# Between two transformer layers: attention projections first and in place, normalised rows and new X on ScalarE

## The chip, the cores and the metric

The kernel runs on one core of a Trainium2 chip. Its engines are TensorE (PE, matmuls and transposes, results in PSUM), VectorE (DVE), ScalarE (ACT), GpSimd (POOL) and SyncE (SP, which here only issues DMAs). Each has its own instruction stream; they meet through semaphores. The metric is the device time of one execution in microseconds, as the median of several runs.

## The reference

Two layers over X of 4 x 1024 tokens with 128 features. Each adds an attention and a mixture of eight experts (two are chosen per token) to the residual, both computed from the normalised rows:

```
x  = L0_attn_x                       # 4 x 1024 x 128
xn = layernorm(x)
x  = x + attn0(xn) + ffn0(xn)        # attn0: 16 heads, then @ Wo0; ffn0: top 2 of 8 experts
xn = layernorm(x)
x  = x + attn1(xn) + ffn1(xn)        # attn1: one head of 128
# ffn1(xn) = xn + ...: it normalises xn once more (ln_g, ln_b), runs abel, gate and experts
# on that, and adds its own input as residual
```

The stage that is edited lies between the layers. It finishes layer 0 (attention output @ Wo0, plus the two chosen experts' rows with their shares), normalises the sum, normalises it a second time, and makes what layer 1 starts from: q, k and v of all tokens (v with Wo1 already multiplied in), the second normalised rows and their transpose XMT, the gate logits, and the new residual X = x + xn.

## The kernel before

The 4096 tokens are 32 blocks of 128, eight tiles of four blocks (512 tokens). `X`, `XN` and `ATT` hold all blocks in SBUF, tokens on partitions. A `phase()` is a stage: it opens its tiles and semaphores, each engine gets a function with its own order of instructions, and at the end all engines meet at a barrier. Nothing schedules: the order on each engine is the order in which it is written.

The phase at hand (lines 1532 to 1757) comes right after the experts of layer 0, whose last result rows are still being sent to `y_rows` by GpSimd when it starts (`send_late_results`, L1570, line L1223 in the profile). SyncE waits for those sends and then loads each tile's expert rows, two DMAs a tile, into `picked` (L674). Per tile t:

- TensorE transposes the attention output (`turn_attention`, L1583), ScalarE copies it to `att_t` (L1654), TensorE multiplies by Wo0 (`project`, L1591). Banks 0 and 1 of PSUM serve this for every tile.
- VectorE, `add_up`: projection plus X into a scratch tile `x1`, one of three (L1707), and eight multiply-adds of the experts' rows (L1715).
- VectorE, `measure`: mean and variance (L1721, L1724). ScalarE, `roots`: two square roots (L1662, L1663), the second for the second normalisation, whose deviation follows from the same variance.
- VectorE, `scale`: reciprocal (L1730), four instructions for the normalised rows `xn`, four for the second ones, `XN` (both L1738).
- GpSimd adds `x1` and `xn` into X (L1573).
- TensorE transposes both kinds of rows (L1600, L1606), ScalarE copies them to `xn_t` and `XMT` (L1670, L1672), TensorE makes q, k (L1614), v (L1620) and the gate products (L1627), ScalarE copies q, k, v out (L1681), and VectorE adds the gate bias (L1745).

VectorE's order is: add up tile 0, then for each t measure t, add up t + 1, scale t, logits of t - 1. TensorE and ScalarE keep attention work two tiles ahead, woven between the products.

## Time and profile before

| | us |
|---|---|
| median of 3 runs | 1218.63 (1217.99 to 1223.62) |
| the profiled execution | 1214.54, its span 1212.8 |
| mean granted clock of TensorE over it | 0.932 of full speed |
| busy in the span: TensorE, VectorE, ScalarE, GpSimd | 1034.8, 812.9, 682.9, 335.6 |
| VectorE busy from 787.9 to 875.1, the phase at hand | 62.09 of 87.2 |

The page divides the span into 40 slices of 30.3 us and gives each engine's busy share in tenths; the phase at hand lies in the slices of the 27th to the 29th digit:

```profile
PE   4774799999999999999879999947888878999865
DVE  2654888889989898888238888558754333334167
DMA  3585363334222422230426666150043344444051
```

In these lines 9 is a slice that is busy to 90% or more. Where VectorE has a high digit and TensorE one too, the shares alone don't tell which of the two waits; the timeline of one round does. In timelines a row is a run of like instructions: start, time to the end of the last, engine, line, operation, tiles, count, and in brackets the idle time ahead of it and what ended that. "PE L1591" means line 1591 of the kernel.

### The profile page before, as it was taken

The page shows a single profiled execution, that of the slowest core. Times are in us where ns is not written, and L with a number is a line of the kernel's source. Part 1 is how long each engine was busy: PE and PEld are TensorE (multiplying, and loading weights), DVE is VectorE, ACT ScalarE, POOL GpSimd, SP SyncE. Part 2 cuts the span into 40 slices and gives each one's busy share as a digit, 9 for nine tenths or more (in the row PEclk, how much of TensorE's full clock was granted, in tenths as well). Part 3 has the DMA queues.
Part 4 walks back from the last instruction along what each step waited for, and adds up shares of the span by engine and source line. Part 5 has one row for each costly group of instructions (what it writes and reads, how often), then busy time and mean ns, then how long its engine had stood idle before and what let it go on. Part 6 is the DMA issues. An engine that isn't in the chain of part 4 may idle for free. (4 is left out here: it accounts for less than half of the span.)

```text
span 1212.8 us, 26125 instructions
## 1 busy us (share of the span) xinstructions
PE 1034.8 (85%) x8696; PEld 674.6 (56%) x8696; DVE 812.9 (67%) x2404; ACT 682.9 (56%) x1180; POOL 335.6 (28%) x444
## 2 busy tenths in 40 slices
PE   4774799999999999999879999947888878999865
PEld 3544133333333333333359999835566658999622
DVE  2654888889989898888238888558754333334167
ACT  0551046666666666666868888625434448777421
POOL 3001137740000000000004555521136723666600
PEclk9977578999999999999989999969889998999979
DMA  3585363334222422230426666150043344444051
GB/s 98 177 271 173 108 201 109 107 88 119 53 53 52 118 53 57 58 108 2 126 67 196 198 200 197 62 142 1 29 118 103 90 101 147 147 150 148 27 156 52
DMA packets 155476, 135.30 MB, mean 112 GB/s; under 512 B 27155, under 2 KB 136060, under 8 KB 155354
## 3 DMA queue, kind: packets, MB, share of 16 engines
q1 hardware_dynamic: 142164, 103.89, 30.5%
q0 software_dynamic: 11680, 29.36, 7.3%
q8 instruction: 68, 1.11, 0.4%
q10 hardware_dynamic: 1510, 0.49, 0.2%
q14 instruction: 54, 0.44, 0.1%
HBM read 82.74 MB, written 47.94 MB: 108 GB/s over the span
## 5 line engine op out<-in xcount | busy, mean ns | idle before, releaser
L1091 ACT ACTIVATE probs<-ps 128x1024 f32<-128x1024 f32 (+3 forms) x384 | 290.7, 813 | 189.8 <-PE ps L1000 133.1
L1118 DVE CUSTOM_DVE_ANT_0 masked<-ps,strip_q 128x384 bf16<-128x384 f32 (+3 forms) x512 | 233.3, 485 | 25.2 <-PE ps L963 20.7
L963 PE MATMUL ps<-ks,qs 48*128 48x512 bf16 (+3 forms) x768 | 228.6, 347 | 17.3 <-DVE maxima L1121 5.9
L1223 POOL DMA_INDIRECT y_rows<-y,places x156 | 156.7, 1004 | 137.2 <-DVE y L1255 94.1
L1121 DVE TENSOR_REDUCE maxima<-ps 128x1 f32<-128x512 f32 x256 | 176.2, 688 | 23.8 <-PE ps L963 20.7
L1016 PE MATMUL ps<-probs,vs 128*32 128x256 f32 (+3 forms) x2048 | 178.9, 425 | 0.3 <-ACT o_sb L1081 0.3
L963 PEld LDWEIGHTS ps<-ks,qs 48*128 48x128 bf16 x768 | 63.8, 94 | 186.7 <-DVE maxima L1118 50.6
L990 PE MATMUL ps<-qs,ks 51*128 51x512 bf16 (+3 forms) x768 | 153.8, 334 | 9.6 <-ACT probs L1091 7.7
L665 POOL DMA_INDIRECT x_slots<-XN,slot_of x128 | 125.2, 978 | 59.4 <-issue 37.8
L653 POOL DMA_DIRECT2D x_slots<-blank x6 | 9.1, 1543 | 275.5 <-PE ps L1016 135.2
L2050 ACT ACTIVATE hid<-ps,vec 128x256 f32<-128x256 f32 x156 | 59.2, 492 | 28.2 <-PE ps L1207 28.1
L2014 PE MATMUL ps<-ATT,hid 128*128 x624 | 73.1, 275 | 1.3 <-DVE y L1255 1.0
L1000 PE MATMUL ps<-half_mask_k,half_ident 64*128 64x128 bf16 x512 | 73.4, 216 | 0.0
L2014 PEld LDWEIGHTS ps<-ATT,hid 128*128 128x128 f32 x624 | 71.3, 192 | 1.8 <-issue 1.8
L1016 PEld LDWEIGHTS ps<-probs,vs 128*32 128x32 f32 x2048 | 41.4, 108 | 50.3 <-issue 40.7
L996 PE MATMUL ps<-half_mask_k,half_ident 64*128 64x64 bf16 x512 | 69.0, 192 | 0.0
L990 PEld LDWEIGHTS ps<-qs,ks 51*128 51x128 bf16 x768 | 44.7, 94 | 35.5 <-ACT probs L1091 23.3
L1207 PE MATMUL ps<-z_parts,wg_parts 128*128 128x256 f32 x468 | 60.9, 286 | 1.7 <-issue 1.7
L1207 PE MATMUL ps<-xt_parts,u_parts 128*128 128x256 f32 x468 | 61.9, 289 | 0.0
L1207 PE MATMUL ps<-xt_parts,w_parts 128*128 128x256 f32 x468 | 61.8, 290 | 0.0
L2079 DVE TENSOR_TENSOR xt_parts<-xt,xt_parts 128x512 fp32r<-128x512 f32 (+1 forms) x20 | 13.6, 679 | 71.0 <-ACT xt_parts L2043 70.9
L1207 PEld LDWEIGHTS ps<-xt_parts,w_parts 128*128 128x128 f32 x468 | 59.7, 198 | 0.2 <-DVE z L1468 0.2
(244 smaller groups left out, 1793.9 us busy)
## 6 DMA issues: line engine op xcount, KB each, us to landing
x_slots<-blank POOLq DMA_DIRECT2D x6, 1872.0 KB, 11.9
w<-in_L_ffn_w_dram SPq DMA_DIRECT2D x86, 128.0 KB, 2.7
wg<-in_L_ffn_wg_dram SPq DMA_DIRECT2D x39, 256.0 KB
picked<-in_L_ffn_w_dram SPq DMA_DIRECT2D x39, 256.0 KB
v_padded<-vpad SPq DMA_DIRECT2D x8, 1024.0 KB, 5.1
vs<-v_padded SPq DMA_DIRECT2D x16, 512.0 KB
picked<-y_rows SPq DMA_DIRECT2D x32, 256.0 KB, 5.1
qk_parts<-parts SPq DMA_DIRECT2D x48, 128.0 KB
```

The costliest lines, as they stand in the source:

```text
L665: pool.indirect_dma_start(x_slots[layer], bass.IndirectOffsetOnAxis(ap=slot_of[:, k, n:n + 1], axis=0), XN[:, n, :], None, bounds_check=NG ...
L963: pe.matmul(ps[:, bank, 0:w], qs[g][rows, a, qb * P:(qb + 1) * P], ks[g][rows, a, kt * TILE:kt * TILE + w], start=True, stop=True).then_in ...
L990: m = pe.matmul(banks[p][:, 0:TILE - skip], ks[g][rows, pair, kb * P:(kb + 1) * P], qs[g][rows, pair, qt * TILE + skip:(qt + 1) * TILE], s ...
L996: pe.matmul(banks[p][:, 0:HALF], half_ident[half, HALF:3 * HALF], half_mask_k[half, HALF:P], start=False, stop=False)
L1000: m = pe.matmul(banks[p][:, 0:P], half_ident[half, 0:P], half_mask_k[half], start=False, stop=True)
L1016: m = pe.matmul(ps[32 * h:32 * (h + 1), 6, lo:hi], vs[g][:, kb, 32 * h:32 * (h + 1)], probs[:, s % 2, 2 * (h % 2) + h // 2, lo - skip:hi - ...
L1091: act.activation(probs[:, s % 2, 2 * pair:2 * pair + 2, 0:w], ps[:, 2 + 2 * (k % 2):4 + 2 * (k % 2), 0:w], ACT.Exp)\
L1118: dve.tensor_tensor_reduce(masked[:, BANKS.index(bank), 0:w], ps[:, bank, 0:w], strip_q[:, TILE - w:], 1.0, NEG, ALU.add, ALU.max, accum_o ...
L1121: dve.tensor_reduce(dst, ps[:, bank, 0:w], AX.X, ALU.max).then_inc(bank_free, 1)
L1207: m = pe.matmul(out, a[:, i], b[:, j], start=start and n == 0, stop=stop and n == 2)
L1223: pool.indirect_dma_start(y_rows[layer], bass.IndirectOffsetOnAxis(ap=places[:, s % PLACES, j:j + 1], axis=0), y[:, s % 2, j, :], None, bo ...
L2014: m = pe.matmul(ps[:, 6, j * P:(j + 1) * P], hid[:, s % 2, f, j * P:(j + 1) * P], u2[:, bass.ds(expert[s, j // 2], 1), f, :].squeeze(1), s ...
```

## The change

- The scratch tile `x1` goes. Projections are added into X in place, and all eight of them come first, ahead of any expert rows (`add_own`); transposes and projections alternate between two pairs of PSUM banks. The experts' rows are added into X as well (`add_experts`).
- VectorE makes two small factors a tile (128x4): `offset` = -mean x rstd and `gain` = rstd + 1. From them ScalarE makes the normalised rows, xn = rstd x X + offset (`normalize`), and the new residual, X = gain x X + offset (`update`), four instructions of 128x128 each, where VectorE made `xn` and GpSimd the new X.
- GpSimd has no work in the rounds any more.
- VectorE's round is: scale t, measure t + 1, add experts of t + 2, values and logits of t - 1. ScalarE takes the roots of t + 1 in the round of t.
- The copy of v moves from ScalarE to VectorE (`take_values`). q, k and v of a tile are announced together.

The core of the diff (the semaphores' names and the tile allocations are left out):

```diff
 def _(pool):
     pool.memset(eps_twice[:], EPS * EPS).then_inc(eps_set, 1)
     send_late_results(pool, 0, sends0)
-    for t in range(NTILE):
-        pool.wait_ge(xn_ready, t + 1)
-        pool.tensor_tensor(X[:, blocks_of(t), :], x1[:, t % 3], xn[:, t % 2], ALU.add)\
-            .then_inc(x_added, 1)
-    pool.wait_ge(x_added, NTILE)
...
     def turn_attention(t):
-        if t > 0:
-            pe.wait_ge(att_out, t)
+        if t > 1:
+            pe.wait_ge(att_out, t - 1)
         for j in range(QT):
-            m = pe.transpose(ps[:, 0, j * P:(j + 1) * P], ATT[:, t * QT + j, :], ident[:])
+            m = pe.transpose(ps[:, 2 * (t % 2), j * P:(j + 1) * P], ATT[:, t * QT + j, :], ident[:])
         m.then_inc(att_turned, 1)
 
     def project(t):
         pe.wait_ge(att_out, t + 1)
-        if t > 0:
-            pe.wait_ge(x1_out, t)
+        if t > 1:
+            pe.wait_ge(own_added, t - 1)
         for j in range(QT):
-            m = pe.matmul(ps[:, 1, j * P:(j + 1) * P], att_t[:, t % 2, j * P:(j + 1) * P], W["wo0"][:],
-                          start=True, stop=True)
+            m = pe.matmul(ps[:, 2 * (t % 2) + 1, j * P:(j + 1) * P], att_t[:, t % 2, j * P:(j + 1) * P],
+                          W["wo0"][:], start=True, stop=True)
         m.then_inc(wo_ready, 1)
 
     def turn_norms(t):
         pe.wait_ge(xn_ready, t + 1)
-        if t > 0:
+        if t == 0:
+            pe.wait_ge(own_added, NTILE)
+        else:
             pe.wait_ge(xn_out, t)
...
     def products(t):
         pe.wait_ge(xn_out, t + 1)
-        for bank, w, ready, out_of in ((5, W["wq1"], q_ready, q_out), (6, W["wk1"], k_ready, k_out)):
-            if t > 0:
-                pe.wait_ge(out_of, t)
-            pe.matmul(ps[:, bank, :], w[:], xn_t[:, t % 2], start=True, stop=True).then_inc(ready, 1)
         if t > 0:
+            pe.wait_ge(qkv_out, t)
             pe.wait_ge(v_out, t)
         else:
             pe.wait_ge(wvo_out, 2)
+        pe.matmul(ps[:, 5, :], W["wq1"][:], xn_t[:, t % 2], start=True, stop=True)
+        pe.matmul(ps[:, 6, :], W["wk1"][:], xn_t[:, t % 2], start=True, stop=True)
         for j in range(QT):
             m = pe.matmul(ps[:, 7, j * P:(j + 1) * P], xn_t[:, t % 2, j * P:(j + 1) * P], wvo[:],
                           start=True, stop=True)
-        m.then_inc(v_ready, 1)
+        m.then_inc(qkv_ready, 1)
...
     turn_attention(0)
-    project(0)
+    for t in range(NTILE):
+        if t + 1 < NTILE:
+            turn_attention(t + 1)
+        project(t)
     pe.transpose(ps[:, 7, 0:P], W["wv1"][:], ident[:]).then_inc(wvo_ready, 1)
-    turn_attention(1)
-    project(1)
     pe.wait_ge(wvo_out, 1)
     pe.matmul(ps[:, 7, 0:D], wv_t[:], W["wo1"][:], start=True, stop=True).then_inc(wvo_ready, 1)
-    for t in range(NTILE + 1):
-        if t + 2 < NTILE:
-            turn_attention(t + 2)
-        if t > 0:
-            turn_norms(t - 1)
-        if t + 2 < NTILE:
-            project(t + 2)
-        if t > 0:
-            products(t - 1)
+    for t in range(NTILE):
+        turn_norms(t)
+        products(t)
...
+    def normalize(t):
+        act.wait_ge(factors_ready, t + 1)
+        if t > 1:
+            act.wait_ge(xn_turned, t - 1)
+        for j in range(QT):
+            m = act.activation(xn[:, t % 2, j, :], X[:, t * QT + j, :], ACT.Identity,
+                               scale=rstd[:, t % 2, 0, j:j + 1], bias=offset[:, t % 2, j:j + 1])
+        m.then_inc(xn_ready, 1)
+
+    def update(t):
+        act.wait_ge(xm_ready, t + 1)
+        for j in range(QT):
+            m = act.activation(X[:, t * QT + j, :], X[:, t * QT + j, :], ACT.Identity,
+                               scale=gain[:, t % 2, j:j + 1], bias=offset[:, t % 2, j:j + 1])
+        m.then_inc(x_updated, 1)
...
     def take_products(t):
-        for dst, src, ready, out_of in (
-                (q_all[:, cols_of(t)], ps[:, 5, :], q_ready, q_out),
-                (k_all[:, cols_of(t)], ps[:, 6, :], k_ready, k_out),
-                (v_all[:, blocks_of(t), :], ps[:, 7, :].rearrange("p (j d) -> p j d", j=QT), v_ready, v_out)):
-            act.wait_ge(ready, t + 1)
-            act.activation(dst, src, ACT.Copy).then_inc(out_of, 1)
+        act.wait_ge(qkv_ready, t + 1)
+        act.activation(q_all[:, cols_of(t)], ps[:, 5, :], ACT.Copy)
+        act.activation(k_all[:, cols_of(t)], ps[:, 6, :], ACT.Copy).then_inc(qkv_out, 1)
 
     act.wait_ge(eps_set, 1)
-    take_attention(0)
+    for t in range(NTILE):
+        take_attention(t)
     take_weights(0, wv_t)
-    take_attention(1)
     take_weights(1, wvo)
-    for t in range(NTILE + 1):
-        if t + 2 < NTILE:
-            take_attention(t + 2)
-        if t > 0:
-            take_norms(t - 1)
-        if t < NTILE:
-            roots(t)
+    roots(0)
+    for t in range(NTILE):
+        normalize(t)
+        update(t)
+        if t + 1 < NTILE:
+            roots(t + 1)
         if t > 0:
             take_products(t - 1)
+        take_norms(t)
+    take_products(NTILE - 1)
...
-    def add_up(t):
-        own = x1[:, t % 3]
+    def add_own(t):
         dve.wait_ge(wo_ready, t + 1)
-        if t > 2:
-            dve.wait_ge(x_added, t - 2)
-        sums.mark(dve.tensor_tensor(own, ps[:, 1, :].rearrange("p (j d) -> p j d", j=QT),
-                                    X[:, blocks_of(t), :], ALU.add))
-        sums.settle()
-        dve.sem_inc(x1_out, 1)
+        dve.tensor_tensor(X[:, blocks_of(t), :],
+                          ps[:, 2 * (t % 2) + 1, :].rearrange("p (j d) -> p j d", j=QT),
+                          X[:, blocks_of(t), :], ALU.add).then_inc(own_added, 1)
+
+    def add_experts(t):
+        dve.wait_ge(own_added, t + 1)
         dve.wait_ge(rows_loaded[t], 32)
         for k in range(2):
             for j in range(QT):
                 n = t * QT + j
-                sums.mark(dve.scalar_tensor_tensor(own[:, j, :], picked[:, k, n, :], share[:, k, n:n + 1],
-                                                   own[:, j, :], ALU.mult, ALU.add))
+                sums.mark(dve.scalar_tensor_tensor(X[:, n, :], picked[:, k, n, :], share[:, k, n:n + 1],
+                                                   X[:, n, :], ALU.mult, ALU.add))
             sums.settle()
 
     def measure(t):
         for j in range(QT):
-            norms.mark(dve.bn_stats(stats[:, t % 2, j, :], x1[:, t % 3, j, :]))
+            norms.mark(dve.bn_stats(stats[:, t % 2, j, :], X[:, t * QT + j, :]))
...
     def scale(t):
         dve.wait_ge(dev_ready, t + 1)
+        if t > 1:
+            dve.wait_ge(x_updated, t - 1)
         norms.mark(dve.reciprocal(rstd[:, t % 2], dev[:, t % 2]))
         norms.settle()
-        if t > 1:
-            dve.wait_ge(xn_turned, t - 1)
-            dve.wait_ge(x_added, t - 1)
-        for norm, ready in ((0, xn_ready), (1, xm_ready)):
-            for j in range(QT):
-                dst = XN[:, t * QT + j, 0:D] if norm else xn[:, t % 2, j, :]
-                norms.mark(dve.tensor_scalar(dst, x1[:, t % 3, j, :], moments[:, t % 2, j, 0:1],
-                                             rstd[:, t % 2, norm, j:j + 1], ALU.subtract, ALU.mult))
-            norms.settle()
-            dve.sem_inc(ready, 1)
+        norms.mark(dve.scalar_tensor_tensor(offset[:, t % 2], moments[:, t % 2, :, 0], -1.0,
+                                            rstd[:, t % 2, 0], ALU.mult, ALU.mult))
+        norms.mark(dve.tensor_scalar(gain[:, t % 2], rstd[:, t % 2, 0], 1.0, None, ALU.add))
+        norms.settle()
+        dve.sem_inc(factors_ready, 1)
+        for j in range(QT):
+            norms.mark(dve.tensor_scalar(XN[:, t * QT + j, 0:D], X[:, t * QT + j, :],
+                                         moments[:, t % 2, j, 0:1], rstd[:, t % 2, 1, j:j + 1],
+                                         ALU.subtract, ALU.mult))
+        norms.settle()
+        dve.sem_inc(xm_ready, 1)
...
-    add_up(0)
     for t in range(NTILE):
-        measure(t)
+        add_own(t)
+    def take_values(t):
+        dve.wait_ge(qkv_ready, t + 1)
+        dve.tensor_copy(v_all[:, blocks_of(t), :], ps[:, 7, :].rearrange("p (j d) -> p j d", j=QT))\
+            .then_inc(v_out, 1)
+
+    add_experts(0)
+    measure(0)
+    add_experts(1)
+    for t in range(NTILE):
+        scale(t)
         if t + 1 < NTILE:
-            add_up(t + 1)
-        scale(t)
+            measure(t + 1)
+        if t + 2 < NTILE:
+            add_experts(t + 2)
         if t > 0:
+            take_values(t - 1)
             gate_logits(t - 1)
+    take_values(NTILE - 1)
     gate_logits(NTILE - 1)
```

The order of VectorE's instructions. Before, one round is (`x1b` is the scratch tile, `xnb` the normalised rows):

```order
L1721 BN_STATS stats<-x1b 128x6 x4
L1724 BN_AGGR moments<-stats 128x2 x4
L1707 TENSOR_TENSOR x1b<-ps,X 128x512
L1715 SCALAR_TENSOR_TENSOR x1b<-picked,share,x1b 128x128 x8
L1730 RECIPROCAL rstd<-dev 128x8
L1738 TENSOR_SCALAR xnb<-x1b,moments,rstd 128x128 x4
L1738 TENSOR_SCALAR XN<-x1b,moments,rstd 128x128 x4
L1745 TENSOR_TENSOR logits<-ps,gb 128x32
```

The add of the projection and both kinds of normalised rows are in it. In the changed kernel a round of VectorE is:

```order
L1736 RECIPROCAL rstd<-dev 128x8
L1738 SCALAR_TENSOR_TENSOR offset<-moments,rstd 128x4
L1740 TENSOR_SCALAR gain<-rstd 128x4
L1744 TENSOR_SCALAR XN<-X,moments,rstd 128x128 x4
L1725 BN_STATS stats<-X 128x6 x4
L1728 BN_AGGR moments<-stats 128x2 x4
L1719 SCALAR_TENSOR_TENSOR X<-picked,share,X 128x128 x8
L1760 COPY v_all<-ps 128x512
L1752 TENSOR_TENSOR logits<-ps,gb 128x32
```

One add of 128x512 and four instructions of 128x128 have left it; two of 128x4 and a copy of 128x512 are new. ScalarE's round before, with the attention copy of a later tile in it:

```order
L1654 ACTIVATE att_t<-ps 128x512
L1670 ACTIVATE xn_t<-ps 128x512
L1672 ACTIVATE XMT<-ps,vecs 128x512
L1662 ACTIVATE dev<-moments,eps 128x4
L1663 ACTIVATE dev<-moments,eps_twice 128x4
L1681 ACTIVATE q_all<-ps 128x512
L1681 ACTIVATE k_all<-ps 128x512
L1681 ACTIVATE v_all<-ps 128x512
```

And in the changed kernel:

```order
L1662 ACTIVATE xnb<-X,offset,rstd 128x128 x4
L1669 ACTIVATE X<-X,offset,gain 128x128 x4
L1653 ACTIVATE dev<-moments,eps 128x4
L1654 ACTIVATE dev<-moments,eps_twice 128x4
L1684 ACTIVATE q_all<-ps 128x512
L1685 ACTIVATE k_all<-ps 128x512
L1677 ACTIVATE xn_t<-ps 128x512
L1679 ACTIVATE XMT<-ps,vecs 128x512
```

Eight instructions of 128x128 have come, two copies of 128x512 have left, and the roots now stand ahead of the copies of q and k, those ahead of `xn_t`. TensorE at the stage's start, as a piece of the difference (- before, + changed; `ident` marks a transpose, `wo` a projection):

```order
-L1583 MATMUL ps<-ident,ATT 128x128 x4
-L1591 MATMUL ps<-wo,att_t 128x128 x4
-L1633 MATMUL ps<-ident,wv 128x128
-L1583 MATMUL ps<-ident,ATT 128x128 x4
-L1591 MATMUL ps<-wo,att_t 128x128 x4
-L1637 MATMUL ps<-wo,wv_t 128x128
```
```order
+L1578 MATMUL ps<-ident,ATT 128x128 x8
+L1586 MATMUL ps<-wo,att_t 128x128 x4
+L1578 MATMUL ps<-ident,ATT 128x128 x4
+L1586 MATMUL ps<-wo,att_t 128x128 x4
+L1578 MATMUL ps<-ident,ATT 128x128 x4
+L1586 MATMUL ps<-wo,att_t 128x128 x4
```

The alternation goes on to the eighth tile, and the products of the normalised rows follow it with nothing of the attention between them.

## Rows read from the trace of the kernel before

**Rows 1.** Timeline, VectorE, stage start: start, us, engine, line, operation, count, [idle before].

```profile
790.53 0.69 DVE L1707 TENSOR_TENSOR x1b<-ps,X 128x512 f32<-128x512 f32 x1 [3.46 <-PE ps L1591]
800.84 2.31 DVE L1715 SCALAR_TENSOR_TENSOR x1b<-picked,share,x1b 128x128 f32<-128x128 f32 x8 [9.62 <-DMA picked<-y_rows]
...
807.81 0.20 DVE L1730 RECIPROCAL rstd<-dev 128x8 f32<-128x8 f32 x1
```

**Rows 2.** Timeline of VectorE, one round from `measure` to the next.

```profile
821.40 0.86 DVE L1721 BATCH_NORM_STATS2 stats<-x1b 128x6 f32<-128x128 f32 x4
822.29 0.38 DVE L1724 BATCH_NORM_AGGREGATE moments<-stats 128x2 f32<-128x6 f32 x4
822.90 0.69 DVE L1707 TENSOR_TENSOR x1b<-ps,X 128x512 f32<-128x512 f32 x1 [0.22 <-DVE moments L1724]
823.74 2.31 DVE L1715 SCALAR_TENSOR_TENSOR x1b<-picked,share,x1b 128x128 f32<-128x128 f32 x8 [0.15 <-DVE x1b L1707]
826.09 0.20 DVE L1730 RECIPROCAL rstd<-dev 128x8 f32<-128x8 f32 x1
826.33 1.11 DVE L1738 TENSOR_SCALAR xnb<-x1b,moments,rstd 128x128 f32<-128x128 f32 x4
827.60 2.10 DVE L1738 TENSOR_SCALAR XN<-x1b,moments,rstd 128x128 f32<-128x128 f32 x4 [0.16 <-DVE xnb L1738]
...
829.95 0.86 DVE L1721 BATCH_NORM_STATS2 stats<-x1b 128x6 f32<-128x128 f32 x4
```

**Rows 3.** Timeline of VectorE, last tile and end of the stage.

```profile
866.76 0.20 DVE L1730 RECIPROCAL rstd<-dev 128x8 f32<-128x8 f32 x1 [0.92 <-ACT dev L1663]
...
874.84 0.19 DVE L1745 TENSOR_TENSOR logits<-ps,gb 128x32 f32<-128x32 f32 x1 [4.14 <-PE ps L1627]
```

**Rows 4.** Windows: busy us (and instructions) of each engine; PEclk; DMA share; GB/s.

```profile
829.95:838.72 8.77, 6.89 (x35) 4.62 (x36) 7.73 (x28) 3.06 (x6) 1.26 (x1) 0.81 0.00 0
...
856.02:864.56 8.54, 5.25 (x33) 3.72 (x31) 7.74 (x28) 4.02 (x8) 1.27 (x1) 0.97 0.00 0
```

**Rows 5.** Timeline of TensorE: projections at the start, first q products, later q products.

```profile
789.34 1.16 PE L1591 MATMUL ps<-wo,att_t 128*128 128x128 f32 x8 [0.75 <-ACT att_t L1654]
...
790.44 0.60 PE L1583 MATMUL ps<-ident,ATT 128*128 128x128 f32 x4
...
815.74 1.91 PE L1614 MATMUL ps<-xn_t,wq 128*128 128x512 f32 x2
...
824.76 1.02 PE L1614 MATMUL ps<-xn_t,wq 128*128 128x512 f32 x2
```

**Rows 6.** Timeline of SyncE: the loads of the expert rows.

```profile
797.30 12.56 SPq L674 DMA_DIRECT2D picked<-y_rows  x16
```

**Rows 7.** The page's DMA issues: KB each, median us to landing.

```profile
picked<-y_rows SPq DMA_DIRECT2D x32, 256.0 KB, 5.1
```

**Rows 8.** Timeline of GpSimd: the update of X in that round.

```profile
827.58 1.27 POOL L1573 TENSOR_TENSOR X<-x1b,xnb 128x512 f32<-128x512 f32 x1 [8.64 <-DVEq L1741]
```

**Rows 9.** Timeline of all engines in the first stage, the same kind of contact.

```profile
26.91 3.51 POOL L420 MEMSET vpad<- 128x4096 f32 x1 [17.67 <-POOLq L196]
...
29.08 2.00 DVE L65 TENSOR_SCALAR xn<-X,moments,rstd 128x128 f32<-128x128 f32 x4
```

**Rows 10.** Groups of instructions by form: count | busy us, mean ns | idle before.

```profile
L1672 ACT ACTIVATE XMT<-ps,vecs 128x512 f32<-128x512 f32 x8 | 6.2, 778 | 5.0 <-PE ps L1606 4.9
...
L1900 ACT ACTIVATE p_t<-ps 128x128 f32<-128x128 f32 x8 | 2.2, 272 | 0.0
...
L2246 DVE COPY non<-ps 128x512 f32<-128x512 f32 x8 | 5.5, 691 | 6.4 <-PE ps L2173 5.1 <-DVE mixed L2257 1.1
```

**Rows 11.** Timeline of ScalarE, four instructions back to back.

```profile
822.27 0.59 ACT L1670 ACTIVATE xn_t<-ps 128x512 f32<-128x512 f32 x1
822.75 0.78 ACT L1672 ACTIVATE XMT<-ps,vecs 128x512 f32<-128x512 f32 x1
823.41 0.30 ACT L1662 ACTIVATE dev<-moments,eps 128x4 f32<-128x4 f32 x1
```

20 lines of the change are left out of this document (10 added, 10 removed).

## The prediction, made before the changed kernel ran

> **What bounds the kernel now.** The chain of waits on the page is spread so thin that it names no stage, so I went to the stage that is edited. The timeline of VectorE shows where the stage lies: the first projection is added at 790.53, and after a wait of 9.62 us for the expert rows the first expert sum starts at 800.84 [rows 1]; the last gate logits start at 874.84 and last 0.19 [rows 3]. The next stage starts only when every engine is through. Between them VectorE goes round eight times. In one of its rounds [rows 2] the starts are 8.55 us apart, and the gaps in it are 0.15 to 0.23 us, the settling of one result before the next instruction reads it. The windows of two such rounds say the same: VectorE 7.73 busy of 8.77 and 7.74 of 8.54, ScalarE 3.06 and 4.02, GpSimd 1.26, TensorE 6.89 at a granted clock of 0.81 and, in the round that holds no attention work, 5.25 at 0.97 [rows 4]. So VectorE sets the round. From the reciprocal of tile 0 (807.81) to that of tile 7 (866.76) is 58.95 us for seven rounds, mean 8.4 with the shorter first and last; from there to the end are 875.03 - 866.76 = 8.3 [rows 1, 3]. What the change is worth is read from these two stretches and from the start.
>
> **The start.** All eight transposes, projections and own adds now stand ahead of the first expert sum. TensorE needs about 1.0 for a projection (0.99 once the weight transpose between 789.34 and 790.44 is taken off) and some 0.5 for four transposes (0.60 with its overlap) [rows 5], 1.5 a tile. ScalarE's copy (0.6) and the add (0.69) lie beside the next tile's transposes and projection, as both have two banks. Eight tiles from 789.3 end at 800.8, and the last add at 801.6, 0.8 behind the landing of the rows. Of that wait of 9.62 us, then, nearly all is filled, and VectorE is 0.8 late. It gets that back before the reciprocal of tile 0, since tile 1's own add (0.84 from start to start) [rows 2] no longer stands there: 807.8 as before. The expert rows of later tiles are asked for up to 13 us earlier than VectorE used them, so I looked at their arrival: 16 loads are issued from 797.30 over 12.56 us [rows 6] and land 5.1 us later [rows 7]. Tile 2's second load is the sixth, issued by 802.0 and landed by about 807; it is now wanted at 811. Later tiles have more room. Cost of the start: 0. Bounds: -0.8 where the projections keep ahead of the rows, and +10 where TensorE runs them at 1.2 GHz (the q products take 1.91 at that level and 1.02 at 2.4 GHz [rows 5], so 1.5 a tile becomes 2.8). Before the change it had just come from dense work there, and its rows are the fast ones, so I take 0.
>
> **VectorE's round.** Removed from it, all by the timeline of a round [rows 2]: the own add, 0.84 from start to start; the first normalised rows, 826.33 to 827.60, 1.27; and the slow part of the second ones. Four of these take 2.10 us, though four of the same operation on the same operands take 1.11 just ahead. The difference is 0.99, and GpSimd's update of X starts at 827.58, 0.02 ahead of them [rows 8]. The first stage shows the same contact: a memset on GpSimd from 26.91 on for 3.51 us, and four instructions of the same kind at 29.08 take 2.00 [rows 9]. With nothing left on GpSimd I take 1.11 (bounds 1.11 and 2.10). Removed together 0.84 + 1.27 + 0.99 = 3.10.
>
> Added: the two small instructions for offset and gain on 128x4 with one settling. The reciprocal on 128x8 takes 0.20 and 0.24 to the next start; two such, overlapping, and a gap of 0.15 make 0.45 (bounds 0.3 and 0.6). And the copy of the values out of PSUM, 0.69 by the row of the same form, `non` [rows 10], 0.70 with its issue. Added 1.15, so 1.95 less a round: the full rounds, 8.54 to 8.77 [rows 4], 8.64 in the middle, become 6.7.
>
> Seven rounds then: the first has no values and logits (6.7 - 0.85 = 5.85), five are full (33.5), the one behind them has no expert sum, which is 2.35 from start to start (6.7 - 2.35 = 4.35). Sum 43.7 against 58.95: **-15.25 us**.
>
> **Does ScalarE keep up?** It takes over eight 128x128 instructions a tile, with scale and bias from a vector each, reading SBUF. No such row is there. From below: a plain 128x128 copy, 0.272. From above: XMT, of the same function with both vectors but four times as wide, 0.778 [rows 10]. XMT stands 0.18 above the plain copies of its width (0.59) [rows 11]; 0.272 + 0.18 = 0.45 is what I take. Back to back an instruction starts some 0.11 before the last has ended (822.27 to 822.75 for 0.59, 822.75 to 823.41 for 0.78) [rows 11], so 0.34 apiece; I use 0.38, since the input is now in SBUF. Groups of four: 1.5 each. ScalarE's round: rows for the transposes 1.5, new X 1.5, roots 0.45, the q and k copies 2 x 0.48, xn_t and XMT 0.48 + 0.66: 5.6 us, under 6.7. Where in the round it lies matters too. Counted from the reciprocal, the factors come at 0.7; normalising ends at 2.3, new X at 3.8, and the next roots (the moments are there at 3.5) at 4.3, while VectorE wants them at 6.7. xn_t is out at 5.9. Then there is one new wait: the products of a tile overwrite the bank from which the values of the last one are copied, and that copy is VectorE's now, from 5.8 to 6.5. So the products start at 6.5, not 5.9, and three at 0.9 (1.02 with its overlap) [rows 5] have q, k and v out at 9.2, which is 2.5 into the next round; ScalarE asks for them at 4.3 there and VectorE at 5.8. Behind that wait in TensorE's queue stand the gate products and the next transposes, done by 4.5 of the next round and wanted by ScalarE at 5.3. Each handover has 0.8 to 3 us of room at 2.4 GHz.
>
> **The tail.** At the end there is no VectorE work to hide behind. ScalarE is in the round before until 2.0 behind the last reciprocal (its own 6.35 less 4.35). Then normalising 1.5, new X 1.5, the q and k copies of tile 6, 1.0, and xn_t 0.6: 6.6. TensorE's products of one tile are the 5.25 of a round [rows 4] less two transposes of 0.60, 4.05 with overlaps counted twice, say 3.8; logits 0.2: 10.6 us against 8.3, **+2.3**.
>
> **TensorE's clock.** It was at 0.81 in one round and at 0.97 in another [rows 4]; 0.81 over 8.77 us is (1 - 0.81) / 0.5 x 8.77 = 3.3 us at 1.2 GHz, which costs 1.7 of TensorE time, and the handovers above have 0.8 to 3, so it is made up within a round or two. The first two rounds follow an idle stretch of 8 us and will be at 1.2 GHz, as they were before. I take **+1.0** for what the two or three such stretches leak through, bounds 0 and 3.
>
> **Sum.** -15.25 + 2.3 + 1.0 = -12 us. The profiled execution took 1214.54 (span 1212.8), so 1202.5 for such a one. It stands 4.1 under the median of the runs shown, 1218.63, which is what is compared: **1206.6 us**, 1.0% faster.
>
> **Rivals.** *ScalarE sets the round.* At the upper bound, 0.66 apiece, it needs 5.3 + 2.55 = 7.9 a round and 2.2 more at the end: 55.3 + 12.8 against 58.95 + 8.3, no gain, 1219. It decides from 0.52 apiece on. For it: eight short instructions where two long ones would do, and no row for them; against: the width of XMT makes most of its price. 0.07. The Trainium skill (VectorE: DVE Perf Modes, the TRN2 errata) speaks for it: VectorE and ScalarE instructions that read SBUF pay a fixed extra latency each, so many small ones are dear, and it advises 512 elements or more. By the estimate from ScalarE: Activation LUTs, What ACT_TABLE_LOAD costs (186 ns, 93 for each vector operand, 0.833 an element, 93 overlapped) one costs 0.39 here and the round 5.7, so by that rule too VectorE stays the bound; no run here shows it yet.
>
> *The second normalised rows stay at 2.10*, because it is not GpSimd that slows them: 8 x 0.99 = 7.9 given back, 1214.5. Against: the two contacts with GpSimd [rows 8, 9]. 0.04.
>
> *The adds hold up GpSimd's last sends*, so that the expert rows land late: seven more adds of 0.69 fall there, at most +4.8, 1211.4. Against: the add at 790.53 took 0.69 beside the sends [rows 1], as at 822.90 without them. 0.03.
>
> *TensorE stays at 1.2 GHz* (the slower side). With the projections gone from the rounds it has 5.25 of work in 6.7 and a gap in each. At 1.2 GHz this is 5.25 x 1.91 / 1.02 = 9.8 a round, and TensorE becomes the bound: 7 x 9.8 - 43.7 = +24.9, and 3.3 in the tail: 1206.6 - 1.0 + 28.2 = 1234. It decides from a mean round of 8.2 us on, when about half of each round is at that level. For it: the clock fell to 0.81 in a round with more work than it will have. Against: at 1.2 GHz TensorE would be busy without a gap, and in the trace it came back to 2.4 GHz out of such a stretch (q products 1.91 at 815.74, 1.02 at 824.76) [rows 5]. 0.05. The Trainium skill (TensorE: Matmul & The Clock Gate, HAM oscillation) has the rule: idle stretches between bursts throttle the array again, so that every burst starts slow. By it each round would begin at 1.2 GHz, which is this rival; the round at 0.97 with 5.25 busy [rows 4] disagrees.
>
> **Chances and range.** Forecast, within some 3 us, 0.81; the rivals 0.07, 0.04, 0.03 and 0.05. The range takes in the bounds of the small unknowns (-2, +3), the runs' own spread of some 3 us, and the two cheaper rivals: 1200.5 to 1214. A measurement here tells 0.5%, 6.1 us, from no change, so 1212.5 is the border. Faster: the forecast and the sends, 0.84; within: 0.12, of which are the ScalarE and the slow-rows cases; slower 0.04.
>
> **What would show it.** In the changed profile: own adds done by 801.6 and the first expert sum right behind; reciprocals 6.7 apart; XN in four of about 0.34; ScalarE's 128x128 at 0.45 and its round under VectorE's; the granted clock 0.8 or more in the rounds; stage end near 863. It is wrong if the reciprocals are over 8 apart, with VectorE waiting for dev, or for qkv behind TensorE at 0.5.

## The result, and the profile after

| | before | changed |
|---|---|---|
| median of the timed runs, us | 1221.12 (1217.99 to 1229.21) | 1205.68 (1201.46 to 1208.5) |
| ratio | | 0.9891, 95% interval 0.9854 to 0.9927 |
| the profiled execution, its span | 1214.54, 1212.8 | 1201.46, 1199.4 |
| mean granted clock | 0.932 | 0.936 |

The changed kernel is 1.1% faster; the forecast was 1206.6 us. To see where the time went I cut VectorE's timeline at the same four places in both profiles: from the end of the last bias add of layer 0 (L1255), which stands just ahead of the stage, to the reciprocal of tile 0 (start); from there to that of tile 7 (rounds); and to the end of the last logits (tail). All later comparisons use these cuts.

| us | start | rounds | tail | stage | behind the stage |
|---|---|---|---|---|---|
| before | 20.75 | 58.95 | 8.27 | 87.97 | 337.77 |
| changed | 20.57 | 42.63 | 10.54 | 73.74 | 339.82 |
| difference | -0.18 | -16.32 | +2.27 | -14.23 | +2.05 |
| predicted | 0 | -15.25 | +2.3 | -12 (with +1.0 for the clock) | 0 |

Ahead of the stage 1.2 us went as well (785.84 against 787.06), in code that is the same.

VectorE's timeline of the changed kernel: the start, one round, and the end of the stage (a row is start, time, engine, line, operation and tiles, count, and the idle time ahead with what ended it):

```profile
789.31 0.69 DVE L1709 TENSOR_TENSOR X<-ps,X 128x512 f32<-128x512 f32 x1 [3.47 <-PE ps L1586]
...
798.24 0.69 DVE L1709 TENSOR_TENSOR X<-ps,X 128x512 f32<-128x512 f32 x1 [0.26 <-PE ps L1586]
800.20 2.31 DVE L1719 SCALAR_TENSOR_TENSOR X<-picked,share,X 128x128 f32<-128x128 f32 x8 [1.26 <-DMA picked<-y_rows]
...
818.98 0.19 DVE L1736 RECIPROCAL rstd<-dev 128x8 f32<-128x8 f32 x1
819.20 0.17 DVE L1738 SCALAR_TENSOR_TENSOR offset<-moments,rstd 128x4 f32<-128x4 f32 x1
819.28 0.16 DVE L1740 TENSOR_SCALAR gain<-rstd 128x4 f32<-128x4 f32 x1
819.59 1.12 DVE L1744 TENSOR_SCALAR XN<-X,moments,rstd 128x128 f32<-128x128 f32 x4
820.86 0.87 DVE L1725 BATCH_NORM_STATS2 stats<-X 128x6 f32<-128x128 f32 x4
821.76 0.38 DVE L1728 BATCH_NORM_AGGREGATE moments<-stats 128x2 f32<-128x6 f32 x4
822.36 2.31 DVE L1719 SCALAR_TENSOR_TENSOR X<-picked,share,X 128x128 f32<-128x128 f32 x8 [0.22 <-DVE moments L1728]
824.71 0.69 DVE L1760 COPY v_all<-ps 128x512 f32<-128x512 f32 x1
825.32 0.18 DVE L1752 TENSOR_TENSOR logits<-ps,gb 128x32 f32<-128x32 f32 x1
825.42 0.19 DVE L1736 RECIPROCAL rstd<-dev 128x8 f32<-128x8 f32 x1
...
849.04 0.20 DVE L1736 RECIPROCAL rstd<-dev 128x8 f32<-128x8 f32 x1 [0.19 <-ACT dev L1654]
...
853.41 0.69 DVE L1760 COPY v_all<-ps 128x512 f32<-128x512 f32 x1 [2.63 <-PE ps L1616]
...
858.60 0.69 DVE L1760 COPY v_all<-ps 128x512 f32<-128x512 f32 x1 [4.20 <-PE ps L1616]
859.39 0.19 DVE L1752 TENSOR_TENSOR logits<-ps,gb 128x32 f32<-128x32 f32 x1
```

What [rows 1] showed as one wait of 9.62 us is filled by adds. They come 1.33 us apart, the last one sooner, and are through at 798.93. The rows land 1.26 later and end the wait, so the loads and not the projections still set the start. Further down, the round from 818.98 to 825.42 is 6.44 us (8.55 in [rows 2]). Four `XN` take 1.12 where they took 2.10, and the longest gap is the settling of the moments, 0.22, so VectorE still sets the round. The seven rounds are 6.11, 6.46, 6.44, 6.44, 6.44, 6.45 and 4.29 long; before they were 8.38, 9.90, 8.56, 8.75, 8.55, 8.75 and 6.06. Behind the last reciprocal the picture turns over: VectorE idles 2.63 and 4.20 us for TensorE's products.

The 9.90 is no round that VectorE sets. VectorE's timeline of the kernel before has this in it:

```profile
821.29 0.19 DVE L1745 TENSOR_TENSOR logits<-ps,gb 128x32 f32<-128x32 f32 x1 [1.50 <-PE ps L1627]
```

VectorE waited 1.50 us for the gate products, as TensorE had run at half the clock since 805.5 (the q products at 815.74 [rows 5]); in the two rounds of 8.75 it waited 0.35 and 0.36 for them in the same way. Against rounds of 8.55 these waits come to 1.75 us of the 16.32 gained.

ScalarE's timeline of the changed kernel, in the same round and in the tail:

```profile
819.54 1.65 ACT L1662 ACTIVATE xnb<-X,offset,rstd 128x128 f32<-128x128 f32 x4 [0.78 <-DVEq L1742]
...
822.63 0.28 ACT L1653 ACTIVATE dev<-moments,eps 128x4 f32<-128x4 f32 x1
...
855.03 0.60 ACT L1677 ACTIVATE xn_t<-ps 128x512 f32<-128x512 f32 x1
```

Its eight short instructions take 3.09 from 819.54 to the first root, 0.39 apiece, and ahead of them it idles 0.78 us, for VectorE's factors. TensorE's timeline, the q products of three rounds:

```profile
819.11 1.10 PE L1613 MATMUL ps<-xn_t,wq 128*128 128x512 f32 x2 [1.58 <-DVE v_all L1760]
...
825.55 2.05 PE L1613 MATMUL ps<-xn_t,wq 128*128 128x512 f32 x2 [1.88 <-DVE v_all L1760]
...
831.99 1.10 PE L1613 MATMUL ps<-xn_t,wq 128*128 128x512 f32 x2 [0.41 <-DVE v_all L1760]
```

TensorE waits 1.58 and 1.88 for the copy of the last tile's values: the new wait, and nobody is behind it in need. The second pair of products ran at half the clock (2.05 against 1.10), and behind it the wait is down to 0.41. This is what the slow stretch did to the rounds. The windows of three rounds (columns: length, then busy of PE, PEld, DVE, ACT, POOL, granted clock, DMA):

```profile
819.30:825.75 6.45, 4.57 (x29) 3.41 (x29) 5.80 (x27) 5.67 (x14) 0.00 (x0) 0.95 0.00 0
825.75:832.19 6.44, 6.03 (x29) 4.03 (x30) 5.79 (x27) 5.66 (x14) 0.00 (x0) 0.79 0.01 4
832.19:838.63 6.44, 4.57 (x29) 3.40 (x29) 5.78 (x27) 5.90 (x15) 0.00 (x0) 1.00 0.00 1
```

TensorE has 4.57 us of work at full clock and 6.03 in the round at 0.79, and the round is 6.44 either way. The 1.46 come out of TensorE's wait for VectorE (1.88, then 0.41), so here the slow stretch costs nothing.

Behind the stage 2.05 us are lost in code that did not change. They sit in the last 27 us of the program (windows of before, then of the changed kernel):

```profile
1185.80:1212.80 27.00, 14.91 (x53) 6.76 (x51) 19.51 (x45) 4.54 (x7) 0.00 (x0) 0.93 0.17 54
```

```profile
1172.40:1199.40 27.00, 15.06 (x46) 6.89 (x46) 17.91 (x39) 4.45 (x7) 0.00 (x0) 0.83 0.16 49
```

The clock is 0.93 in one and 0.83 in the other, and the same 27 us hold 45 instructions of VectorE or 39. I come back to this under the last run.

### The profile page after: what moved, and what is told of

The parts are those of the page before. It is cut to its first block and busy times, and to the rows that moved or that the text cites. A ratio compares the mean times of both kernels' runs of the same rounds, so it can differ in the third digit from the quotient of the medians.

```text
span 1199.4 us, 26166 instructions
## 1 busy us (share of the span) xinstructions
PE 1027.8 (86%) x8696; PEld 670.6 (56%) x8696; DVE 803.7 (67%) x2396; ACT 700.9 (58%) x1236; POOL 325.6 (27%) x436
## 3 DMA queue, kind: packets, MB, share of 16 engines
q8 instruction: 68, 1.11, 0.4%
## 5 line engine op out<-in xcount | busy, mean ns | idle before, releaser
L963 PE MATMUL ps<-ks,qs 48*128 48x512 bf16 (+3 forms) x768 | 228.7, 347 | 17.5 <-DVE maxima L1118 6.0
```

What stands on the lines that cost most here:

```text
L963: pe.matmul(ps[:, bank, 0:w], qs[g][rows, a, qb * P:(qb + 1) * P], ks[g][rows, a, kt * TILE:kt * TILE + w], start=True, stop=True).then_in ...
```

## Experiments

The forecast was borne out, so the question was whether for its reasons. One run takes GpSimd's add out of the kernel before, three take back one part of the change each, two shift work between engines, two load one engine each, one joins what the others point to and one repeats the changed kernel. Each was also timed against before on the same chip; but executions of one kernel lie up to 17 us apart (1202.0 to 1219.3 in the last run), so for the mechanism I read the stage, and the times stand in a table at the end.

**GpSimd's add taken out of the kernel before.**

```diff
-                for t in range(NTILE):
-                    pool.wait_ge(xn_ready, t + 1)
-                    pool.tensor_tensor(X[:, blocks_of(t), :], x1[:, t % 3], xn[:, t % 2], ALU.add)\
-                        .then_inc(x_added, 1)
...
```

The waits for these adds go as well. The kernel leaves out the update of layer 1's residual.

> The kernel before, with GpSimd's adds of x1 and xn left out, so the residual of layer 1 is not updated; nothing else. Theory (GpSimd's add holds up the first of the four second normalised rows): the four go from 2.10 to 1.11 us, VectorE's round from 8.64 to 7.65, seven rounds and the last tile save 7.9, so the stage from the first own add to the last logits goes from 84.5 to about 76.6 and the kernel is 7 to 8 us faster than before. Rival (these four are slow by themselves): they stay at 2.10 and the time at that of before.

The stage took 80.48, 7.49 less than before. VectorE's timeline of this kernel, where [rows 2] had 2.10:

```profile
833.62 0.20 DVE L1723 RECIPROCAL rstd<-dev 128x8 f32<-128x8 f32 x1
833.86 1.11 DVE L1730 TENSOR_SCALAR xnb<-x1b,moments,rstd 128x128 f32<-128x128 f32 x4
835.13 1.11 DVE L1730 TENSOR_SCALAR XN<-x1b,moments,rstd 128x128 f32<-128x128 f32 x4 [0.15 <-DVE xnb L1730]
...
841.10 0.20 DVE L1723 RECIPROCAL rstd<-dev 128x8 f32<-128x8 f32 x1
```

Both kinds of rows take 1.11 and the round is 7.48. So it was GpSimd that held up the second ones, and half of what the change gains in the stage is to have nothing on GpSimd at that moment. In the trace of the kernel before it is the first of the four that is long: 1.334 us where the others take 0.336, and it ends at 828.93, just behind GpSimd's add (828.85). The Trainium skill (SBUF — State Buffer, Who interferes with whom) has the mechanism: VectorE and GpSimd share a pair of SBUF ports, which one of them holds for a whole instruction. That the first instruction ends with GpSimd's add agrees with it. The timed ratio, 0.9987 (0.9955 to 1.0019), does not show these 7.5 us: they would be 0.9938, outside its interval. The table at the end takes this up.

**Projections back in the rounds** (three ahead, the other five one a round, each with its copy on ScalarE and its add on VectorE; one pair of banks). Only TensorE's part of the edit is shown.

```diff
-                for t in range(NTILE):
-                    turn_norms(t)
-                    products(t)
+                for t in range(NTILE):
+                    if t + 3 < NTILE:
+                        turn_attention(t + 3)
+                    turn_norms(t)
+                    if t + 3 < NTILE:
+                        project(t + 3)
+                    products(t)
```

> The changed kernel with only three projections ahead and those of tiles 3 to 7 back in the rounds of tiles 0 to 4, each with its add on VectorE. Theory (VectorE's own instructions set the round): five rounds become 0.6 to 0.85 longer, 7.1 to 7.3, the others stay; 3 to 4 us slower than the changed kernel. Rival (the start is worth more than its adds, since TensorE has 1.5 more in each round and falls behind at 1.2 GHz): rounds over 8, 8 us or more slower. Second rival (the wait for the rows hid nothing): no difference.

Stage 78.98, +5.24 over the changed kernel: between the two expectations. VectorE's timeline:

```profile
826.90 0.69 DVE L1711 TENSOR_TENSOR X<-ps,X 128x512 f32<-128x512 f32 x1 [0.52 <-PE ps L1586]
827.51 0.68 DVE L1762 COPY v_all<-ps 128x512 f32<-128x512 f32 x1
```

An own add costs 0.61 from start to start, the lower of my two figures, and waiting on top, 1.13 for the first and 0.35 to 0.52 for the others: the projection stands in TensorE's queue behind the transposes and is ready too late. The five rounds with such an add are 5.5 us longer together, 1.1 each. The start was 20.46, the same: the five adds ahead of the rows cost nothing there, so the whole of an add and its wait is gained by moving it.

**First normalised rows back on VectorE.**

```diff
-                    dve.sem_inc(factors_ready, 1)
+                    if t > 1:
+                        dve.wait_ge(xn_turned, t - 1)
+                    for j in range(QT):
+                        norms.mark(dve.tensor_scalar(xn[:, t % 2, j, :], X[:, t * QT + j, :],
+                                                     moments[:, t % 2, j, 0:1], rstd[:, t % 2, 0, j:j + 1],
+                                                     ALU.subtract, ALU.mult))
+                    norms.settle()
+                    dve.sem_inc(xn_ready, 1)
...
```

ScalarE's `normalize` goes.

> The changed kernel with the four normalised rows of a tile back on VectorE (ScalarE still makes new X, and GpSimd is idle). Theory (VectorE sets the round): 1.27 more in each of seven rounds, 6.45 to 7.7, so 8.9 in the rounds; at the end ScalarE's 1.55 for them goes and VectorE's 1.27 come, so 8 to 9 us slower than the changed kernel. Rival (ScalarE is nearly as late, and giving it less lets the round shrink elsewhere): less than 4 us slower.

Rounds of 7.59, +1.14 each, the first and the last +0.9, and a stage of 80.71, +6.97 where the theory had 8 to 9: its mechanism, with a smaller size. The four instructions cost 1.27 from start to start, but 0.11 of it fills the time in which the factors settled: `XN` began 0.31 behind `gain` with nothing in between (819.28 to 819.59 above), and `xnb` starts 0.20 behind it. The tail is 0.47 shorter, as ScalarE is freer there.

**Values back on ScalarE.**

```diff
-                    act.activation(k_all[:, cols_of(t)], ps[:, 6, :], ACT.Copy).then_inc(qkv_out, 1)
+                    act.activation(k_all[:, cols_of(t)], ps[:, 6, :], ACT.Copy)
+                    act.activation(v_all[:, blocks_of(t), :], ps[:, 7, :].rearrange("p (j d) -> p j d", j=QT), ACT.Copy)\
+                        .then_inc(qkv_out, 1)
...
```

VectorE's copy and TensorE's wait for it go.

> The changed kernel with the copy of v back on ScalarE. By instructions VectorE's round falls from 6.45 to 5.84 and ScalarE's rises from 5.56 to 6.04, so ScalarE should set it. Theory: round 6.05, six of them save 0.4 each, 2.4 us, and the tail, where ScalarE makes one copy more twice, gives back 0.5 to 1: 1.5 to 2 us faster than the changed kernel. Rival A (VectorE still sets it): round 5.85, 3.6 us faster. Rival B (the longer chain on ScalarE makes TensorE's products late): round 6.5 or more, no gain.

VectorE's rounds fell to 5.84 (one took 6.20: 0.35 more idle ahead of its expert sums, from a cause that the trace does not show), and yet the stage gained only 0.83 (72.91). VectorE's timeline has one long gap, at the last round:

```profile
849.54 0.19 DVE L1737 RECIPROCAL rstd<-dev 128x8 f32<-128x8 f32 x1
...
855.50 0.19 DVE L1753 TENSOR_TENSOR logits<-ps,gb 128x32 f32<-128x32 f32 x1 [2.81 <-PE ps L1622]
```

ScalarE's has none until then, round after round (`xnb` of one tile 6.02 or 6.03 behind that of the last; with the values it is the longer round of the two), and its second root for the last reciprocal ends at 854.29:

```profile
844.65 1.69 ACT L1661 ACTIVATE xnb<-X,offset,rstd 128x128 f32<-128x128 f32 x4
...
850.67 1.71 ACT L1661 ACTIVATE xnb<-X,offset,rstd 128x128 f32<-128x128 f32 x4
...
853.94 0.35 ACT L1653 ACTIVATE dev<-moments,eps_twice 128x4 f32<-128x4 f32 x1
```

TensorE's timeline, the q products whose round the gap lies in:

```profile
850.23 2.08 PE L1612 MATMUL ps<-xn_t,wq 128*128 128x512 f32 x2 [1.45 <-ACT xn_t L1676]
```

VectorE goes ahead by 0.18 a round, within the slack of the handovers, until there is nothing left to be ahead of: the last round takes 6.07 instead of 4.29. The five rounds ahead gain 2.65 together, the last gives back 1.78, and the tail, with one more copy in ScalarE's chain, 0.22. Two things are in the 1.78. ScalarE's root alone would have let the last reciprocal start at about 854.3, in a round of 4.8: some 0.5 us are what ScalarE gives back. The other 1.3 are TensorE's clock: its products ran at half of it in that round (2.08 for q, 1.13 a round earlier), and VectorE waited for the gate products behind them. Both figures are my estimates from these rows. So ScalarE is behind VectorE here, as the theory had it, but this run does not show the whole price of it; the run with ScalarE loaded does.

**New X back on GpSimd**, behind both kinds of rows, in place.

```diff
+                for t in range(NTILE):
+                    pool.wait_ge(xm_ready, t + 1)
+                    pool.wait_ge(xn_ready, t + 1)
+                    pool.tensor_tensor(X[:, blocks_of(t), :], X[:, blocks_of(t), :], xn[:, t % 2], ALU.add)\
+                        .then_inc(x_updated, 1)
...
```

ScalarE's `update` goes, and its `normalize` waits for GpSimd.

> The changed kernel with the new X made by GpSimd again (X + xn in place, 1.27 us a tile, once both kinds of rows are out), so four ScalarE instructions a tile less. Theory (VectorE's instructions set the round, ScalarE only the tail; GpSimd now falls beside statistics and expert sums): rounds stay at 6.45, sum 42.6, the tail shrinks by ScalarE's 1.54 and what it had piled up, 10.5 to about 8.5; stage 73.7 to 72. Rival (GpSimd's add holds up whatever VectorE does beside it, as it did the second rows): 1 to 1.3 more in each round, stage 79 to 81.

Stage 72.79, 0.95 less. GpSimd's timeline:

```profile
823.93 1.27 POOL L1574 TENSOR_TENSOR X<-X,xnb 128x512 f32<-128x512 f32 x1 [5.20 <-ACT xnb L1669]
```

and VectorE's, beside it:

```profile
823.46 0.87 DVE L1724 BATCH_NORM_STATS2 stats<-X 128x6 f32<-128x128 f32 x4
824.36 0.38 DVE L1727 BATCH_NORM_AGGREGATE moments<-stats 128x2 f32<-128x6 f32 x4
824.97 2.34 DVE L1718 SCALAR_TENSOR_TENSOR X<-picked,share,X 128x128 f32<-128x128 f32 x8 [0.22 <-DVE moments L1727]
```

GpSimd does the same 1.27 us of work and costs VectorE 0.03 here, 0.11 at most in a round: it lies beside the statistics (0.87 and 0.38, as with GpSimd idle), and only its last 0.23 beside the sums. The sums are not free of it, as the ninth run shows. What matters is not that GpSimd works but beside which instruction. So for the new X ScalarE was not needed, only another moment. I had expected 2 us from the tail, 0.57 came, and 0.3 of the gain is in the start, which the edit does not touch.

**Both: new X on GpSimd, values on ScalarE** (the two edits above).

> New X on GpSimd as in the run before this, and the copy of v on ScalarE. ScalarE's round is then 5.56 - 1.54 + 0.48 = 4.5, VectorE's 5.84. Theory: full rounds of 5.84, and no pile on ScalarE that the last round pays, so reciprocal 0 to 7 in 5.5 + 5 x 5.84 + 3.9 = 38.6, tail 9, stage 68, 5 to 6 us under the changed kernel's 73.7. Rival (contact with GpSimd): rounds of 6.8 to 7.1, stage 75 or more.

Stage 71.57, more than expected. Rounds of 5.86 (one of 6.19, with the same 0.35 of idle as above), but the last took 5.35 and the tail 10.15. TensorE's timeline, the products of two tiles:

```profile
846.30 1.62 PE L1618 MATMUL ps<-xn_t,wq 128*128 128x512 f32 x2 [1.59 <-ACT xn_t L1676]
847.72 1.91 PE L1619 MATMUL ps<-xn_t,wk 128*128 128x512 f32 x2
...
853.01 1.13 PE L1618 MATMUL ps<-xn_t,wq 128*128 128x512 f32 x2 [0.43 <-ACT xn_t L1676]
...
858.04 1.13 PE L1618 MATMUL ps<-xn_t,wq 128*128 128x512 f32 x2 [0.43 <-ACT xn_t L1676]
```

The first pair ran at half the clock (1.91 for two k products, 1.02 at full) where nothing could hide it: in the last round VectorE has no expert sums left and waited 2.08 us for the gate products. The same round took 3.77 in the ninth run, where the clock was full, so the slow stretch cost some 1.5 us here. After it two tiles start 5.03 apart: at the end of the stage each goes through TensorE and ScalarE in turn, whatever VectorE does.

**ScalarE loaded** with four more 128x128 instructions a round.

```diff
+                    for j in range(4):
+                        act.activation(extra[:, j, :], X[:, t * QT + j, :], ACT.Identity,
+                                       scale=gain[:, t % 2, j:j + 1], bias=offset[:, t % 2, j:j + 1])
```

> The changed kernel with four more ScalarE instructions of 128x128 a tile, of the same kind, into a scratch tile ahead of new X: ScalarE's round from 5.56 to 7.1. Theory (a round is the longer of the two streams; a shortfall is hidden until VectorE has used up its lead of about 2 us, then paid): the first two or three rounds stay near 6.45, later ones go to 7.1, and the tail has 1.54 more; stage 73.7 to 78 or 80. Rival (the handovers have so much room that VectorE's stream alone counts): rounds 6.45, only the tail 1.5 longer, stage 75.3. Second rival (short ScalarE instructions and VectorE's disturb each other): over 82.

Stage 80.39 (+6.65). Rounds of 6.10, 6.85 and 6.67, then 7.10 four times, which is ScalarE's stream of 5.56 and 4 x 0.385; the last of these takes 4.29 in the changed kernel, and its reciprocal waited 1.74 for ScalarE's root. The tail is 12.07, +1.53 for 1.54 more on ScalarE. This measures ScalarE's room in the changed kernel: 0.9 us a round, a little over two short instructions. The rival "ScalarE sets the round" needs 0.52 apiece; they take 0.385. By an estimate from the figures of the Trainium skill (ScalarE: Activation LUTs, What ACT_TABLE_LOAD costs) one is 0.48 long and starts 0.39 behind the last; the trace agrees with 0.480 and 0.385.

**TensorE loaded** with three more k products of 512 columns a tile.

```diff
-                    pe.matmul(ps[:, 6, :], W["wk1"][:], xn_t[:, t % 2], start=True, stop=True)
+                    for _ in range(4):
+                        pe.matmul(ps[:, 6, :], W["wk1"][:], xn_t[:, t % 2], start=True, stop=True)
```

> The changed kernel with each tile's k product made four times instead of once: 2.6 us more TensorE work a round at 2.4 GHz, 5.1 at 1.2. TensorE needs some 4.4 a round at 2.4 GHz in the changed kernel, 7.0 here. Theory (a busy TensorE keeps or regains 2.4 GHz, so the round follows its work): rounds of 7.2 to 7.8, tail 2.6 longer, mean granted clock in the rounds over 0.9, stage 81 to 85. Rival (the clock stays at 1.2 GHz between bursts): rounds of 11 or more, stage over 100.

Stage 85.55, rounds of 7.42 (the first two 6.11 and 6.88), tail 14.92. The stage lies a little over the expected 85, as the tail grew by 4.38 and not by 2.6: the products of two tiles lie in it. TensorE's timeline has only the handover from `xn_t` as a gap, and the granted clock over the rounds was 0.91 (0.82 in the changed kernel):

```profile
832.57 1.12 PE L1613 MATMUL ps<-xn_t,wq 128*128 128x512 f32 x2 [0.25 <-ACT xn_t L1678]
```

With 2.6 us more work a tile the round grew by 0.98, so TensorE's room was 1.6 us a round at full clock: enough for the 1.46 that the round at 0.79 took of it. Where the clock stays at half, as the rival had it, rounds would be 11 or more; TensorE did not stay there, neither here nor with less work.

**The best version that the runs point to**: new X on GpSimd, values on ScalarE, q and k alternating between two pairs of banks, and `xn_t` copied ahead of the last tile's products.

```diff
-                    pe.matmul(ps[:, 5, :], W["wq1"][:], xn_t[:, t % 2], start=True, stop=True)
-                    pe.matmul(ps[:, 6, :], W["wk1"][:], xn_t[:, t % 2], start=True, stop=True)
+                    pe.matmul(ps[:, 5 * (1 - t % 2), :], W["wq1"][:], xn_t[:, t % 2], start=True, stop=True)
+                    pe.matmul(ps[:, 6 - 5 * (t % 2), :], W["wk1"][:], xn_t[:, t % 2], start=True, stop=True)
...
+                    take_norms(t)
                     if t > 0:
                         take_products(t - 1)
-                    take_norms(t)
```

The waits for the banks move with this, and v is copied ahead of q and k.

> New X on GpSimd and the copy of v on ScalarE as in e6, and what bounded e6's tail taken away: q and k of odd tiles go to PSUM banks 0 and 1, free by then, so that TensorE need not wait for the copies of the tile before; ScalarE copies xn_t and XMT of a tile ahead of the products of the last one, and v first of these. Theory (in the last two rounds the loop xn_t, products, copies, xn_t of 5.0 us a tile was the bound): reciprocal 0 to 7 in 6.1 + 5 x 5.86 + 4.1 = 39.5, tail 10.2 to 8.0; stage 20.3 + 39.5 + 8.0 = 68, against 73.7 of the changed kernel and 71.6 of e6. Rival (v's single bank keeps the loop closed): stage 71 to 72.

Stage 70.16, rounds 40.35, tail 9.39: 3.6 less than the changed kernel, not 5.7. Of the rounds' excess over the 39.5 expected, 0.8 lies in the third, which took 6.65. GpSimd's and VectorE's timelines there:

```profile
816.86 1.27 POOL L1574 TENSOR_TENSOR X<-X,xnb 128x512 f32<-128x512 f32 x1 [5.38 <-ACT xnb L1670]
```

```profile
817.12 3.12 DVE L1721 SCALAR_TENSOR_TENSOR X<-picked,share,X 128x128 f32<-128x128 f32 x8 [0.22 <-DVE moments L1730]
```

The normalised rows came late in this round, so GpSimd's add, 0.8 us later in the round than elsewhere, fell beside the expert sums for 1.01 us. They took 3.12 instead of 2.31, and the first of the eight has it all: 1.159 us, where the others take 0.34. So multiply-adds are held up by GpSimd too, which was the rival of the fifth run; there it was only 0.23 us of overlap that kept it small. ScalarE's timeline at the last tiles:

```profile
841.98 0.57 ACT L1678 ACTIVATE xn_t<-ps 128x512 f32<-128x512 f32 x1
...
846.94 0.60 ACT L1678 ACTIVATE xn_t<-ps 128x512 f32<-128x512 f32 x1 [0.75 <-PE ps L1603]
```

From one `xn_t` to the next are 4.96 us though the banks are free: the rows of the last tile come behind the five copies of the one before, and their transposes behind the rows. The tail is a chain through ScalarE's order, and banks are not its bound. The time was 1202.53 us.

**The changed kernel again**, on the same chip as the last one.

> The changed kernel itself, unaltered, on the same chip. Theory (what differs between executions outside the stage is TensorE's clock in long stages and at the end, and no work of this change): the stage again at 73.5 to 74.5, its start 20.3 to 20.6, rounds 42.5 to 43, tail 10.5; the time ahead of the stage and behind it may be several us off those of the first profile. Rival (the 13 us include chance in the stage): stage over 76.

1206.82 us. The stage repeats: 74.49, its rounds 42.48, its tail 10.55; only its start is 0.9 longer, and longer than I had expected. VectorE's timeline:

```profile
814.92 2.31 DVE L1719 SCALAR_TENSOR_TENSOR X<-picked,share,X 128x128 f32<-128x128 f32 x8 [0.95 <-DMA picked<-y_rows]
```

The expert rows again ended the wait, 15.25 behind L1255 and not 14.36, though GpSimd's last send ended 9.05 behind it both times. So the start can't be told to better than 0.9 us. The rest of the program does not repeat. Its profiled execution took 1217.36, 15.9 more than the first, and 13.8 of these lie ahead of the stage, which began at 799.67 and not at 785.84. The windows from 100 to 620 us of the first profile and then of this one:

```profile
100.00:620.00 520.00, 472.49 (x4855) 196.43 (x4856) 426.78 (x1480) 308.61 (x427) 80.20 (x82) 0.94 0.32 87
```

```profile
100.00:620.00 520.00, 479.35 (x4728) 194.92 (x4728) 426.87 (x1477) 300.29 (x416) 79.90 (x80) 0.90 0.31 87
```

The same code at a clock of 0.94 and of 0.90: fewer instructions done, by some 3%, in the same 520 us. Over the twelve profiles the stage began anywhere from 781.3 to 799.7. So the last kernel's stage is shorter in its profile, by 3.6 and by 4.3 us than in the two of the changed kernel, but its advantage in time (4.3 us in the medians) is within what such runs differ by. Behind the stage the profiles fall into two kinds: the last 27 us at a clock of 0.93 in two of them (before and the ninth run; 337.8 and 338.2 us behind the stage) and at 0.83 to 0.85 in the other ten (339.3 to 341.8). The kernel before without GpSimd's add is among the ten, so the slow end does not need the changed order.

What the stage gained against before (87.97) in the profile, and what the time gained on the same chip (ratio times before's median, with its 95% interval), in us:

| | stage | time |
|---|---|---|
| changed kernel | 14.2 | 13.3 (8.9 to 17.8) |
| before without GpSimd's add | 7.5 | 1.6 (-2.3 to 5.5) |
| projections in the rounds | 9.0 | 5.7 (1.9 to 9.5) |
| first rows on VectorE | 7.3 | -0.1 (-3.8 to 3.5) |
| values on ScalarE | 15.1 | 10.7 (6.0 to 15.5) |
| new X on GpSimd | 15.2 | 17.5 (9.7 to 25.3) |
| both | 16.4 | 13.3 (6.3 to 20.2) |
| ScalarE loaded | 7.6 | 8.0 (2.9 to 13.2) |
| TensorE loaded | 2.4 | 1.8 (-2.1 to 5.7) |
| the best version | 17.8 | 11.6 (7.2 to 15.9) |
| changed kernel again | 13.5 | 7.4 (3.0 to 11.8) |

In four of them (before without GpSimd's add, first rows on VectorE, the best version, the repeat) the stage's gain lies outside the interval of the time's: 6 to 7 us of it are not in the time. The order of events in the stage is shown; how much of it reaches the program's time is not. Part may be what lies behind the stage, 337.8 us in the one profile of before and 1.5 to 4 more in ten others, if before's timed executions mostly have the good end. That stays open, as there is one profile of before.

## Why the prediction was right, step by step

The forecast came out, and so did its main step, that VectorE's instructions set the round and shrink it; the clock's term did not, and two steps were right for reasons that were partly wrong.

- *VectorE sets the round.* Seen: it is busy or settling all through it. The rounds were predicted at 43.7 and took 42.63. Of the removed work, GpSimd's contact (0.99) is shown by the first run, which also ends the rival of the second rows, and the first rows by the third; the own add back in the rounds costs about 1.1 with its wait, not 0.84, but before [rows 2] that wait did not exist, so it adds nothing to the gain here. Of the added work both terms were too high: the factors put 0.61 between reciprocal and `XN` where 0.24 stood before `xnb`, so 0.37 and not 0.45; the copy of the values starts 0.61 ahead of the next instruction, not 0.70. 8.55 - 3.10 + 0.37 + 0.61 = 6.43, measured 6.44. The other 0.1 of my 6.7 came from taking the middle of before's rounds (8.64) for the clean one (8.55): the longer of the two holds a wait of 0.36 for TensorE. The 58.95 that I set against the new rounds held 1.75 of such waits, most of it in the round of 9.90, which I had not looked at; they went too. The first round took 6.11 and not 5.85: VectorE idles 0.49 ahead of its statistics at 808.65, where it idles 0.15 in other rounds, and the trace doesn't say why.
- *The start costs nothing.* Right in sum (-0.18), but for a reason that I had wrong: I put a tile at 1.5 us on TensorE and VectorE 0.8 late. A tile takes 1.33, so the adds end 1.4 earlier than I said, counted from L1255, and VectorE still waits 1.26 for the rows. The first expert sum starts 14.36 behind L1255 (13.78 before). The rival of the held-up sends has no part in that: GpSimd's last send ends 9.05 behind L1255, and 9.03 before. The missing own add of tile 1 gives it back ahead of the reciprocal (6.21 from the sum to it, 6.97 before).
- *ScalarE keeps up.* 0.385 apiece against 0.38, round 5.56 against 5.6. The duration of one, 0.48, was put at 0.45. This ends the rival that ScalarE sets the round, which needed 0.52.
- *The new wait for the values.* There, 1.88 on TensorE, and harmless.
- *The tail, +2.3.* Measured +2.27, and step by step as worked out: behind the last reciprocal (849.04) ScalarE is in the round before for 1.96 us (2.0 in the working), `xn_t` is out at 6.59 (6.6), and TensorE's products and the logits take 3.95 (4.0). What I had not seen is a second chain close behind: the products of tile 6, their copies and the next `xn_t`. With a quarter less on ScalarE (fifth run) the tail shortened by 0.57 only, with a quarter more (seventh) it grew by 1.53.
- *The clock's leak, +1.0.* This step missed: no round of the changed kernel is longer for a slow stretch. Such a stretch takes 1.46 a round from TensorE's wait of 1.88. The leak was in the kernel before, with 1.75. Where rounds are shorter it came back: some 1.3 us in the last round of the fourth run and 1.5 in that of the sixth.
- *TensorE stays at 1.2 GHz.* It fell there and came back each time, and the rounds ran at 0.82 in the mean (0.87 in the repeat). The Trainium skill's rule (TensorE: Matmul & The Clock Gate, HAM oscillation), by which idle stretches bring it down again, has longer idle stretches in its case than the 1.9 us between bursts here (2.3 once in the repeat), and that each burst starts slow does not show: the q products behind a wait of 1.88 took 2.05 in the first profile, and twice 1.10 behind a wait of 1.88 in the repeat.

The 12 us of the forecast were thus 14.2 in the stage, of which the profile shows 13.1 for the whole execution and the two timed comparisons 13.3 and 7.4. The 2.2 between 12 and 14.2 are the rounds (1.07), the start (0.18) and the clock's 1.0. That the time came within 1 us of the forecast is in part luck: the stage was 2.2 off, and executions differ by more.

## What to carry to other kernels

Before moving work away from an engine that holds up another, look at what runs beside it: moving it beside statistics, which it does not hold up, gave the same gain as a third engine did, as long as it stayed clear of the multiply-adds. When the engine that set the round gets faster, sum the stream of each other engine over a whole round and compare: a lead that hides a slower engine is used up, and then its stream is the round (7.10 in the run with ScalarE loaded). Before reading a last round, look for slow stretches of TensorE in it: no long work covers them there. And judge a change in one stage by that stage's own anchors in two profiles; the program's total moves more by itself.

## What the runs showed of the hardware

I had not expected contact between GpSimd and VectorE to be so selective: a 1.27 us add on GpSimd held up four instructions that scale rows (`TENSOR_SCALAR`) by 0.99 and, laid beside statistics, cost nothing (0.87 and 0.38 either way). Beside multiply-adds it cost 0.03 for 0.23 us of overlap and 0.81 for 1.01. Nor that the same code over 520 us would be given a clock of 0.90 in one execution and 0.94 in another; the stage began 14 us later there, which is as much as the change itself is worth.
